# Adjacency stage of a graph network: who widens the one-hots, who issues the record loads, and when PE does its products

## The diff under test

The f32 copy of the source one-hots is made by GpSimd, as the product of the one-hot with itself (0 and 1 stay what they are). SP issues the record loads, between the second and the third store of a turn; its stores, and the register reads for them, lag four turns behind the load that stands beside them. PE makes the products of a turn after the transposes of the next one. ACT keeps two stages, with the eviction one turn behind.

```diff
@@ -726,49 +726,58 @@
         s_hs, s_wide, s_hot, s_ptr, s_sums, s_turned, s_acc, s_init = (
             room.sem(n) for n in ("s_hs", "s_wide", "s_hot", "s_ptr", "s_sums", "s_turned", "s_acc", "s_init"))
 
-        def store(engine, tiles):
-
-            def stage(n, b, first):
-                _, at = nc.values_load_multi_w_load_instructions(
-                    mem["entry"][0:1, bass.ds(n * G + tiles[0], len(tiles))], engines=[engine.engine], min_val=0,
-                    max_val=NB * ROW + SPARE - 1,
-                    skip_runtime_bounds_check_because="tile_tables takes them from pairs and spare places")
-                for k, j in enumerate(tiles):
-                    engine.wait_ge(s_acc, n * G + (j + 1))
-                    place = mem["ADJ"][bass.ds(at[k], ROW)].rearrange("(p h d) c -> p h d c", p=P, h=2)
-                    engine.dma_start(place[:, :, 0], acc[:, b * G + j].rearrange("p (h c) -> p h c", h=2)
-                                     ).then_inc(s_out[b], 16)
-            return stage
-
         with nc.Block() as block:
             @block.gpsimd
             def _(pool):
 
+                def widen(n, b, first):
+                    pool.wait_ge(s_hs, n + 1)
+                    if past(n, 2):
+                        pool.wait_ge(s_sums, n - 1)
+
+                    nc.gpsimd.tensor_tensor(hs_wide[:, b % 2], turned[:, b, :, 2], turned[:, b, :, 2], ALU.mult
+                                            ).then_inc(s_wide, 1)
+
                 nc.gpsimd.dma_start(mem["META"], mem["meta"][:]).then_inc(s_second, 16)
                 nc.gpsimd.dma_start(mem["PLACE2"], mem["place2"][:]).then_inc(s_second, 16)
+                in_turns(pool, [(widen, 0)], SLOTS)
                 pool.wait_ge(s_second, 32)
 
             @block.sync
             def _(sp):
-                in_turns(sp, [(store(sp, (0, 1, 2, 3)), 0)], SLOTS)
+                at = {}
+
+                def load(n, b, first):
+                    if not first:
+                        sp.wait_ge(s_weighted, n - 3)
+                    sp.dma_start(rec[:, b], numbers(mem, n, CW, GATES)).then_inc(s_rec[b], 16)
+
+                def entries(n, b, first):
+                    _, at[b] = nc.values_load_multi_w_load_instructions(
+                        mem["entry"][0:1, bass.ds(n * G, G)], engines=[sp.engine], min_val=0,
+                        max_val=NB * ROW + SPARE - 1,
+                        skip_runtime_bounds_check_because="tile_tables takes them from pairs and spare places")
+
+                def store(tiles):
+
+                    def stage(n, b, first):
+                        for j in tiles:
+                            sp.wait_ge(s_acc, n * G + (j + 1))
+                            place = mem["ADJ"][bass.ds(at[b][j], ROW)].rearrange("(p h d) c -> p h d c", p=P, h=2)
+                            sp.dma_start(place[:, :, 0], acc[:, b * G + j].rearrange("p (h c) -> p h c", h=2)
+                                         ).then_inc(s_out[b], 16)
+                    return stage
+
+                in_turns(sp, [(entries, 4), (store((0, 1)), 4), (load, 0), (store((2, 3)), 4)], SLOTS)
                 for b in range(SLOTS):
                     sp.wait_ge(s_out[b], 16 * G * NG // SLOTS)
 
             @block.scalar
             def _(act):
-                def load(n, b, first):
-                    if not first:
-                        act.wait_ge(s_weighted, n - 3)
-                    act.dma_start(rec[:, b], numbers(mem, n, CW, GATES)).then_inc(s_rec[b], 16)
-
-                def widen(n, b, first):
-                    act.wait_ge(s_hs, n + 1)
+                def weighted(n, b, first):
+                    act.wait_ge(s_hot, n + 1)
                     if past(n, 2):
                         act.wait_ge(s_sums, n - 1)
-                    nc.scalar.copy(hs_wide[:, b % 2], turned[:, b, :, 2]).then_inc(s_wide, 1)
-
-                def weighted(n, b, first):
-                    act.wait_ge(s_hot, n + 1)
                     for j in range(G):
                         last = nc.scalar.activation(hd_weighted[:, b % 2, j], hd[:, b, j], ACT.Copy,
                                                     scale=rec[:, b, j, W - CW:W - CW + 1])
@@ -783,7 +792,7 @@
                     act.dma_start(mem["OHT"][bass.ds(n, 1)].rearrange("g p c -> p (g c)"),
                                   turned[:, b].rearrange("p g k c -> p (g k c)")).then_inc(s_oht[b], 16)
 
-                in_turns(act, [(load, 0), (widen, 2), (weighted, 2), (store_turned, 3)], SLOTS)
+                in_turns(act, [(weighted, 0), (store_turned, 1)], SLOTS)
                 for b in range(SLOTS):
                     act.wait_ge(s_oht[b], 16 * NG // SLOTS)
 
@@ -809,7 +818,7 @@
                                                 hd_weighted[:, b % 2, j], start=True, stop=True)
                     last.then_inc(s_sums, 1)
 
-                in_turns(pe, [(turn, 0), (products, 0)], SLOTS)
+                in_turns(pe, [(turn, 0), (products, 1)], SLOTS)
 
             @block.vector
             def _(dve):
```

## What the kernel has to compute

```python
# L1: five steps                         # L2: ten steps
m = segment_sum(w[:, None]*h[row], col)  # agg = segment_sum(f[src]*edge_weight[:, None], dst)
h = 0.2*m + 0.8*x                        # f   = 0.9*agg + 0.1*feat
```

```python
counts_block  += hs.T @ hd                  # bf16
weights_block += hs.T @ (hd * edge_weight)  # f32, so hs is needed in f32 as well
```

## Baseline

| | us |
|---|---|
| median of 3 runs | 10494.32 (10489.14 to 10498.4) |
| the profiled execution, its own time | 10492.66 |
| its span in the trace | 10490.8 |
| adjacency: ACT's widening copies, first to last start | 1596.0 to 3175.2 (372 of them) |
| one turn, from SP's 1322 stores between 1699.5 and 3099.4 | 4.24 |

### One profiled run, no edit

The page is one execution under the profiler, slowest core; times in us unless marked ns, Lnnn a source line. Parts: engine busy times, 40 slices in busy tenths (PEclk is TensorE's granted clock), DMA queues, the critical chain, the costliest instruction groups (busy, mean ns, idle before and its releaser), DMA issues. The chain is left out here.

```text
span 10490.8 us, 327137 instructions
## 1 busy us (share of the span) xinstructions
PE 7747.3 (74%) x107650; PEld 6196.9 (59%) x107651; DVE 6048.7 (58%) x19883; ACT 3715.5 (35%) x13000; POOL 4665.6 (44%) x6218
## 2 busy tenths in 40 slices
PE   2999975565665867994997699589948788973333
PEld 1777754555555756993896599479824344443333
DVE  6444457777775778886889688788840100012222
ACT  3222215666662324662665366356600000010000
POOL 0677760000004653551553255145536566717776
PEclk9999998777777988996998799799969899955555
DMA  8222226777777977992996499289848799911112
GB/s 316 59 59 60 60 48 199 219 218 220 219 220 217 309 229 187 248 248 60 244 248 170 132 248 248 75 226 248 227 178 329 302 360 366 365 30 21 21 21 20
DMA packets 2230019, 1959.98 MB, mean 187 GB/s; under 512 B 1473445, under 2 KB 1872325, under 8 KB 2191077
## 3 DMA queue, kind: packets, MB, share of 16 engines
q1 hardware_dynamic: 1872642, 1712.86, 54.0%
q10 hardware_dynamic: 252000, 173.83, 5.5%
q0 software_dynamic: 105216, 71.18, 4.0%
HBM read 1481.79 MB, written 473.73 MB: 186 GB/s over the span
## 5 line engine op out<-in xcount | busy, mean ns | idle before, releaser
L1608 POOL TENSOR_TENSOR s_rest<-s_msg 128x196 f32<-128x196 f32 x1488 | 762.5, 512 | 2078.1 <-ACT s_msg L1590 1739.9
L1207 PE MATMUL s_gotd<-m_table_d,s_hot 128*128 x17856 | 1363.0, 205 | 204.1 <-DMA s_hot<-OHT 194.8
L1590 ACT ACTIVATE s_msg<-s_gotd,s_es 128x49 f32<-128x49 f32 x5952 | 1304.2, 303 | 48.4
L1207 PE MATMUL s_small<-m_table_s,s_hot 128*128 x17856 | 1280.0, 185 | 9.1 <-issue 9.0
L1207 PEld LDWEIGHTS s_gotd<-m_table_d,s_hot 128*128 128x128 bf16 x17856 | 989.3, 96 | 377.8 <-DMA s_hot<-OHT 196.3
L1870 POOL DMA_INDIRECT REC<-m_sums x800 | 950.8, 1188 | 352.7 <-issue 345.9
L456 POOL DMA_INDIRECT REC<-rec,place x800 | 943.4, 1179 | 329.1 <-issue 214.3
L1903 PE MATMUL p_acc<-p_row,p_feats 128*64 128x512 f32 (+1 forms) x4032 | 900.4, 570 | 160.5 <-DMA p_row<-ADJ 158.7
L1641 DVE TENSOR_REDUCE s_tops<-s_mt 128x512 f32 (+1 forms) x1488 | 1014.6, 682 | 4.8 <-PE s_mt L1551 4.5
L1207 PEld LDWEIGHTS s_small<-m_table_s,s_hot 128*128 128x128 bf16 x17856 | 993.5, 97 | 11.2 <-issue 11.2
L2133 POOL DMA_INDIRECT l_row<-H,l_rec x816 | 794.0, 973 | 461.8 <-issue 248.5
(11 more groups left out here) (418 smaller groups left out, 19889.0 us busy)
## 6 DMA issues: line engine op xcount, KB each, us to landing
s_hot<-OHT SPq DMA_DIRECT2D x1488, 384.0 KB, 3.9
p_row<-ADJ SPq DMA_DIRECT2D x288, 1600.0 KB
ADJ<-a_acc SPq DMA_DIRECT2D x1488, 128.0 KB, 2.6
s_rec<-REC SPq DMA_DIRECT2D x1488, 98.0 KB, 3.7
OHT<-a_turned ACTq DMA_DIRECT2D x372, 384.0 KB, 2.5
g_hot<-OHT SPq DMA_DIRECT2D x372, 384.0 KB, 3.9
REC<-fill SPq DMA_DIRECT2D x124, 624.0 KB, 10.1
g_rec<-REC SPq DMA_DIRECT2D x372, 108.0 KB, 3.7
```

The lines of the kernel that those rows point to most:

```text
L1207: last = nc.tensor.matmul(out, hot, table[k][:, bass.ds(at, w)], start=(k == 0), stop=(k == 2))
L1590: last = nc.scalar.activation(msg[:, b % KEPT, j], gotd[b % KEPT][:, j, SW:2 * SW], ACT.Copy, scale=es[:, b % 2, j:j + 1])
L1608: nc.gpsimd.tensor_tensor(rest[:, b % KEPT].rearrange("p g w -> p (g w)"), msg[:, b % KEPT].rearrange("p g w -> p (g w)"), upper(msg[:, b ...
```

## A guess before measuring

The prediction took SP's queue as the bound of the adjacency stage: 372 x (4.88 - 4.24) = +238 us, less perhaps 18 us for first and last turns, giving 10715 us, range 10610 to 10790.

## On the chip

| | us |
|---|---|
| before, median of 8 runs beside it | 10495.48 |
| after, median of 8 runs | 10706.57 (10693.83 to 10713.19) |
| ratio after / before | 1.02, 95% interval 1.0189 to 1.0211 |
| span of the profiled execution, before and after | 10490.8 and 10694.4 |

The whole difference lies in the adjacency stage. VectorE's first and last sum of that stage start at 1610.2 and 3181.1 us before, and at 1614.5 and 3389.4 us after. That is 204.0 us more between them, and the whole span grew by 203.6 us. Between 1700 and 3100 us a turn lasts 4.24 us before and 4.77 us after (4.78 us up to 3300 us).

A forecast was written before the change was run, and what follows sets the result against it.

The forecast's parts named there:

- SP's turn gets full and costs time by itself: Adjacency stage: SP, with 4.09 us of work a turn, also issues the record load and needs 4.88 us.
- The terms of that sum: SP's turn in the adjacency stage: 4.09 us of present work plus 0.79 us for the record load, 4.88 us.
- nobody else would need as long as SP: Adjacency stage: no other engine needs SP's 4.88 us a turn; VectorE is busy about 3.1 us.
- PE's products had room when they came a turn later: Adjacency stage: PE's products, made one turn later, have room within SP's turn of 4.88 us.
- VectorE wait for records or store buffers instead of for PE: Adjacency stage: VectorE would wait for store buffers or records, no longer for PE; no size given.
- GpSimd's product: The widening in the adjacency stage: a single GpSimd instruction, estimated at 1.4 us from 512 ns for 196 elements.
- The rival that the prediction named: SP's 1.72 us between turns is hidden waiting; VectorE sets about 3.5 us a turn, 10220 us; faster had chance 0.11.

## Afterwards

### Why the prediction was right in its time and wrong in one of its steps

The main cause of the outcome (1.02 times the time before, 10706.57 against 10495.48 us) is a loop between VectorE and PE that comes from making PE's products one turn behind its transposes. It sets the pace of the kernel after, at 4.78 us a turn in the adjacency stage, where a turn took 4.24 us. Right below it stands a second limit, SP's queue, which has the record load to issue besides four stores: 4.73 us a turn with the lag taken out. Each is enough for the slowdown: with the record loads back on ACT the kernel took 10704.73 us, with PE's lag taken out 10667.71 us, and only with both taken out did it fall to 10391.75 us.

That it is the loop that comes last after the change is seen in its trace, here in one turn (start, duration in us):

```profile
2407.24 1.29 DVE L842 TENSOR_SCALAR a_hd<-m_iota_bf,a_rec 128x128 bf16<-128x128 bf16 x4
...
2408.58 0.23 PE L806 MATMUL a_ptr<-m_ident_bf,a_hd 128*128 128x128 bf16 x1 [1.97 <-DVE a_hd L842]
...
2410.50 0.74 PE L817 MATMUL a_sums<-a_hd_weighted,a_hs_wide 128*128 128x128 f32 x2
...
2411.57 0.48 DVE L855 SCALAR_TENSOR_TENSOR a_acc<-a_acc,m_keep,a_sums 128x256 f32<-128x256 f32 x1 [0.63 <-PE a_sums L817]
...
2411.96 0.44 DVE L842 TENSOR_SCALAR a_hd<-m_iota_bf,a_rec 128x128 bf16<-128x128 bf16 x1
```

PE's transposes start 0.05 us after the destination one-hots end, the first sum 0.33 us after the last product, and the next one-hots 0.39 us after the sum starts. It is so in all of the 294 turns from 1700 to 3100 us: 0.06 to 0.14 us at the first place and 0.23 to 0.33 us at the second. Before the change, PE took up the transposes 1.2 to 4.3 us after the one-hots, and with the lag taken out of the kernel after, the first sum starts 2.5 to 5.4 us after the product: there the loop is open. SP, for its part, issues a store 2.2 us after its sum is ready, on average, in the kernel after; with the lag taken out, where SP is the limit, it is 4.3 us, and VectorE then waits for its records.

**That SP's turn gets full and costs time by itself: right, but it isn't what comes last in the kernel after.** The prediction took 4.09 us of SP's work a turn, 0.79 us for the load, 4.88 us in all, and 10715 us. (It wrote 3 x 0.79 + 1.72 as 4.08; it is 4.09, which the sum used.) SP alone, with PE's lag taken out, goes at 4.73 us without ever waiting for a sum; moving nothing but the loads to SP made the kernel before 1.0277 times as long; and issuing each load in two halves, with the same bytes, cost 197 us more. An engine that does nothing but issue can be the limit, though no line of busy times shows it.

**The terms of that sum: two errors that nearly cancel.** The load takes 0.88 us of SP, not 0.79: its DMA instruction 0.62 us, the rest registers and a wait that is already met. But the register read of the four places, which was 0.70 us a turn before, fell to 0.42. So SP's work became 4.78 us a turn and not 4.88. The same read took 0.75 us where ACT still widened and SP issued the loads, and 0.30 us on average in the four kernels in which GpSimd widened and ACT issued the loads. What lengthens it stays open. The Trainium skill, page "DMA: Bandwidth & Descriptors", section "Latency and other measured facts", gives such a `tensor_load` a floor of about 600 ns; the traces here have reads of 0.30 us by the hundred (302 of 302 in one stretch with only the widening moved to GpSimd), so the measured number holds.

**That nobody else would need as long as SP, and that PE's products had room when they came a turn later: wrong.** This is the step that failed. The prediction compared VectorE's busy time (3.1 us a turn) with SP's 4.88 us, and did not follow who waits for whom. Before, VectorE took up the sums of a turn two turns after its one-hots, and PE made them in the turn of the one-hots: there was a turn between. With the lag, PE makes them in the turn between, and only after the next destination one-hots and their transposes; VectorE then takes the first sum just ahead of the destination one-hots of its turn. So each turn holds in series PE's eight transposes and eight products, the way to VectorE, one sum and four one-hots. In the kernel with the loads on ACT one such round took 5.35 us, with PE at half clock throughout, and the next 4.23 us, with most of PE's work at full clock; the mean of its 292 turns was 4.80 us. In the kernel after, the turns cluster in the same way, a quarter under 4.15 us and half over 5.28. The lag alone, put into the kernel before, cost 1.28% (interval 1.06 to 1.51%). The prediction also had VectorE wait for records or store buffers instead of for PE; after, it waits 279.0 us for PE's sums and 7.9 us for records in 1400 us. What the prediction described is the kernel with the lag taken out, where VectorE waits 199.6 us for records in 1400 us.

**The clock has a part in that, but only through the loop.** PE's granted clock was 0.77 of full speed (2.4 GHz) in the middle of the stage before and 0.67 after, a mean of stretches at either level, 1.2 and 2.4 GHz. In the kernel after, the transposes and products of a turn take 1.95 us together at full clock and 3.59 us at half, and in the loop that difference goes straight into the turn: the turns with PE at half clock throughout, 151 of 294, take 5.25 us or more, and the shortest, at full clock, 3.64 us. With only the widening on GpSimd the clock was 0.77; there the 120 turns whose products ran at half clock and the 162 at full clock both took 3.98 us on average.

**GpSimd's product: smaller than estimated, with a cost that wasn't foreseen.** It took 1.04 us, where 1.4 us was estimated, and the prediction had it harm nobody. In fact it holds up VectorE. The rows of destination one-hots are, before,

```profile
L833 DVE TENSOR_SCALAR a_hd<-m_iota_bf,a_rec 128x128 bf16<-128x128 bf16 x1320 | 242.6, 248 | 0.0
```

and after

```profile
L842 DVE TENSOR_SCALAR a_hd<-m_iota_bf,a_rec 128x128 bf16<-128x128 bf16 x1173 | 317.7, 330 | 0.0
```

that is 248 ns of mean duration against 330 ns. The median hardly moves (248 and 242 ns) but the longest goes from 251 to 939 ns: in every turn the first of the four is held, for 0.60 us on average, and the other three are untouched. Per turn the four take 0.74 us before and 1.08 us after. By the section "Who interferes with whom" of the page "SBUF — State Buffer" of the Trainium skill, a VectorE instruction in a two-port mode, which `tensor_scalar` can enter, and a GpSimd instruction exclude each other, and the later one waits for the end of the other; the trace agrees, with one-hots that end 0.54 us after the product in all of 294 turns, which is the end of the held one-hot and the three behind it. This 0.35 us lies in the loop: lag and widening together took 10704.73 us, the lag alone 10617.47 us.

**The rival that the prediction named,** that SP's 1.72 us between two turns' stores was hidden waiting and the kernel would get faster, didn't hold: those gaps are SP's own register read and loop instructions in the trace. But SP wasn't what came last before the change. ACT was: from the start of one widening copy to the next it took 4.06 to 4.15 us in three turns of four and about 4.67 us in the fourth, in which its loop branches back. That makes 4.24 us on average, the whole turn, and all gaps between its instructions beyond their usual length come to under 15 us in 1400. SP waited 49.1 us there. In the profile's row of the copies,

```profile
L768 ACT CAST a_hs_wide<-a_turned 128x512 f32<-128x512 bf16 x330 | 203.8, 618 | 510.9 <-PE a_sums L808 185.8 <-DVE a_turned L827 168.9 <-issue 156.1
```

the 510.9 us of idle time are the time in which ACT issues its two DMAs and branches, and not waiting. That fits the runs: taking the 0.62 us copy off ACT, with all of SP's issues left in place, brought the time from 10489.62 to 10391.75 us, where VectorE was the next to be full.

That the time was met is luck. It was worked out for SP, and the loop, which the prediction didn't see, happened to be as high. The same reasoning, put to the kernel with the loads back on ACT, expected 10430 to 10500 us and was wrong by over 200 us.

### What to carry to other kernels

Before an operation moves to another engine, make the account of that engine with its issues, register reads and branches, not with its busy time; a queue that only issues DMAs can be full. Before a stage gets a lag, write down the loop that it closes: which engine's next instruction stands behind the result that the lag delays, and what that round takes when PE runs at half clock. And when one undone part leaves the time where it was, take out the others one by one before that part is cleared: here the three parts alone gave -0.95%, +1.28% and +2.77%, and the three together +2.0%.

### What the runs showed of the hardware that was not expected

- A GpSimd product of 128x512 (bf16 in, f32 out) took 1039 ns. The bf16 one-hot of VectorE (128x128, 248 ns) that met it took up to 947 ns, in the kernel with only the widening on GpSimd.
- A DMA instruction on SP takes 0.54 us for 256 pieces of 512 bytes and 0.62 us for 512 pieces of 24 bytes, and 0.39 us for half of the latter. With registers and a wait that is met, a store occupies SP for 0.79 us at the least and a record load for 0.88 us on average.
- SP's read of four registers took from 0.29 to 0.96 us: 0.30 on average in the kernels with the widening on GpSimd and the loads on ACT, 0.70 in the kernel before, 0.75 with the loads on SP and the widening on ACT.
- The turn in which ACT's loop branches back, each fourth, was longer than its neighbours by about 0.6 us in the kernel before (4.67 us against 4.06 to 4.15), with no wait in it.
